# The norm of the last tile split between VectorE and GpSimd, with its halves apart in buffer and output

## What was changed

In the last tile the two halves of 256 positions now lie apart in the buffer `rend` and in the output, each with its 8 blocks in a row; the host puts the order right. All pair sums of the second half are made by VectorE. GpSimd centres and scales five of the sixteen half blocks, blocks 6 and 7 of the first half and 5 to 7 of the second, after VectorE has written its last pair sum; it reads mean and reciprocal root from copies that ScalarE writes to `acc`. VectorE's passes go over 2 or 3 blocks in place of 4, in another order, and seven smaller stores (five from SyncE, two from ScalarE) take the place of four. A small Ln on `warm` is put ahead of ScalarE's squares. The sigmoid of the last tile writes the new layout and waits for both stores of that buffer.

```diff
         def halves(t, k, n, h):
             return t[:, k * N:(k + n) * N].rearrange("p (k n) -> p k n", k=n)[:, :, h * H:(h + 1) * H]
 
-        def over4(t):
-            return bass.AP(t, 0, [[N, 128], [0, 4], [1, H]])
+        def rhalf(k, n, h):
+            return rend[:, h * 4 * N + k * H:h * 4 * N + (k + n) * H]
+
+        def rblocks(k, n, h):
+            return rhalf(k, n, h).rearrange("p (k n) -> p k n", k=n)
+
+        def over(t, n):
+            return bass.AP(t, 0, [[N, 128], [0, n], [1, H]])
+
+        def over_acc(first, n):
+            return bass.AP(acc, first, [[2 * N, 128], [0, n], [1, H]])
 
         mean4 = bass.AP(psm, 0, [[N, 128], [0, 4], [1, N]])
         rstd4 = bass.AP(psq, 0, [[N, 128], [0, 4], [1, N]])
...
                     if t < T and j < 3:
                         for k in ((0, 1), (2, 3, 4), (5, 6, 7))[j]:
                             load_y1(t, k)
-            yl = yt[LAST].rearrange("p (k n) -> p k n", k=NB)
-            for h in range(2):
-                for j in range(2):
-                    sp.wait_ge(s_end_app, 2 * h + j + 1)
-                    sp.dma_start(out=yl[:, 4 * j:4 * j + 4, cols(h)],
-                                 in_=halves(rend, 4 * j, 4, h)).then_inc(s_end_out, 16)
+            def store_end(h, lo, hi, count):
+                first = h * 4 * N + lo * H
+                sp.wait_ge(s_end_app, count)
+                sp.dma_start(out=yt[LAST][:, first:first + (hi - lo) * H],
+                             in_=rhalf(lo, hi - lo, h)).then_inc(s_end_out, 16)
+
+            store_end(0, 0, 2, 1)
+            store_end(0, 2, 4, 2)
+            store_end(0, 4, 6, 3)
+            store_end(1, 0, 2, 4)
+            store_end(1, 2, 5, 5)
             for i in range(2):
                 for h in range(2):
                     sp.wait_ge(s_yo[i][h], 16 * (T // 2 - i))
-            sp.wait_ge(s_end_out, 64)
+            sp.wait_ge(s_end_out, 5 * 16)
+            sp.wait_ge(s_end_outg, 2 * 16)
 
         @block.gpsimd
         def _(g):
...
             def res_half(j):
                 h, k = j // 8, j % 8
                 g.wait_ge(s_om, 8 * LAST + j + 1)
-                zb = half(rend, k, h)
-                g.tensor_tensor(out=zb, in0=zb, in1=half1(k, h), op=ALU.add).then_inc(s_res, 1)
-
-            def pair_half(h, k):
-                g.wait_ge(s_res, 8 * LAST + 8 * h + 4 + k + 1)
-                g.tensor_tensor(out=half(zs, k, h), in0=half(rend, k, h), in1=half(rend, 4 + k, h),
-                                op=ALU.add).then_inc(s_zs, 1)
+                g.tensor_tensor(out=rhalf(k, 1, h), in0=rhalf(k, 1, h), in1=half1(k, h),
+                                op=ALU.add).then_inc(s_res, 1)
+
+            def apply_pool(h, lo, n):
+                g.wait_ge(s_end_st, h + 1)
+                g.wait_ge(s_end_mc, h + 1)
+                g.tensor_tensor(out=rblocks(lo, n, h), in0=rblocks(lo, n, h), in1=over_acc(h * H, n),
+                                op=ALU.subtract).then_inc(s_end_subg, 1)
+                g.wait_ge(s_end_rc, h + 1)
+                g.wait_ge(s_end_subg, h + 1)
+                g.tensor_tensor(out=rblocks(lo, n, h), in0=rblocks(lo, n, h), in1=over_acc(N + h * H, n),
+                                op=ALU.mult).then_inc(s_end_appg, 1)
 
             for h in range(2):
                 for k in range(NB - h):
                     res_half(8 * h + k)
-                    if h == 1 and 4 <= k < 6:
-                        pair_half(h, k - 4)
+            g.wait_ge(s_zsv, 8)
+            apply_pool(0, 6, 2)
+            apply_pool(1, 5, 3)
 
         @block.scalar
         def _(a):
...
                 t, k = n // 8, n % 8
                 gidx = 24 * t + 8 + k
                 a.wait_ge(s_grp, gidx + 1)
+                if t == LAST:
+                    a.wait_ge(s_yo[t % 2][0], 16 * (t // 2))
+                    a.wait_ge(s_yo[t % 2][1], 16 * (t // 2))
+                    a.activation(out=rend[:, :].rearrange("p (h k n) -> p h k n", h=2, k=NB)[:, :, k, :],
+                                 in_=bank[gidx % 6][:, :].rearrange("p (h n) -> p h n", h=2),
+                                 func=AF.Sigmoid).then_inc(s_r, 1)
+                    return
                 if t >= 2:
                     a.wait_ge(s_yo[t % 2][k // 4], 16 * (t // 2))
                 a.activation(out=blk(rb[t % 2], k), in_=bank[gidx % 6][:, :], func=AF.Sigmoid).then_inc(s_r, 1)
...
                 if s in Q_FIRST:
                     rstd(Q_FIRST[s])
 
+            a.activation(out=warm[:, :], in_=eps[:, :], func=AF.Ln)
+
             def square_half(h, k, n, added, count):
                 a.wait_ge(added, count)
                 if h == 0 and k == 0:
                     a.wait_ge(s_stat, 2 * T - 1)
-                a.activation(out=halves(zqb, k, n, h), in_=halves(rend, k, n, h), func=AF.Square).then_inc(s_zq, 1)
+                a.activation(out=halves(zqb, k, n, h), in_=rblocks(k, n, h), func=AF.Square).then_inc(s_zq, 1)
 
             def statistics(h):
                 a.wait_ge(s_end_st, h + 1)
                 a.activation(out=endv[:, cols(h)], in_=pm[h][:, 0:H], func=AF.Square).then_inc(s_end_sq, 1)
+                if h == 0:
+                    a.wait_ge(s_zqs, 2 * T - 1)
+                a.activation(out=acc[:, h * H:(h + 1) * H], in_=pm[h][:, 0:H], func=AF.Copy).then_inc(s_end_mc, 1)
                 a.wait_ge(s_end_var, h + 1)
                 a.activation(out=endv[:, cols(h)], in_=endv[:, cols(h)], func=AF.Ln,
                              bias=eps[:, 0:1]).then_inc(s_end_ln, 1)
                 a.wait_ge(s_end_ln, h + 1)
                 a.activation(out=pq[h][:, 0:H], in_=endv[:, cols(h)], func=AF.Exp,
                              scale=-0.5).then_inc(s_end_rs, 1)
+                a.activation(out=acc[:, N + h * H:N + (h + 1) * H], in_=endv[:, cols(h)], func=AF.Exp,
+                             scale=-0.5).then_inc(s_end_rc, 1)
 
             for k in range(0, NB, 2):
                 square_half(0, k, 2, s_res, 8 * LAST + k + 2)
...
             square_half(1, 6, 1, s_res, 8 * LAST + 8 + 7)
             square_half(1, 7, 1, s_rend, 1)
             statistics(1)
+            for h, lo in ((0, 6), (1, 5)):
+                a.wait_ge(s_end_appg, h + 1)
+                a.dma_start(out=yt[LAST][:, h * 4 * N + lo * H:(h + 1) * 4 * N],
+                            in_=rhalf(lo, NB - lo, h)).then_inc(s_end_outg, 16)
 
         @block.vector
         def _(v):
...
                 h, k = j // 8, j % 8
                 v.wait_ge(s_r, 8 * LAST + k + 1)
                 v.wait_ge(s_grp, 24 * LAST + 16 + j + 1)
-                zb = half(rend, k, h)
-                v.tensor_tensor(out=zb, in0=zb, in1=bank[(24 * LAST + 16 + j) % 6][:, 0:H],
+                v.tensor_tensor(out=rhalf(k, 1, h), in0=rhalf(k, 1, h), in1=bank[(24 * LAST + 16 + j) % 6][:, 0:H],
                                 op=ALU.mult).then_inc(s_om, 1)
 
             def variance_half(h):
...
                 v.tensor_tensor(out=endv[:, cols(h)], in0=pq[h][:, 0:H], in1=endv[:, cols(h)],
                                 op=ALU.subtract).then_inc(s_end_var, 1)
 
-            def centre_half(h, j):
-                zb = halves(rend, 4 * j, 4, h)
-                v.tensor_tensor(out=zb, in0=zb, in1=over4(pm[h]), op=ALU.subtract).then_inc(s_end_sub, 1)
-
-            def scale_half(h, j):
+            def centre_half(h, lo, n):
+                v.wait_ge(s_end_mc, h + 1)
+                v.tensor_tensor(out=rblocks(lo, n, h), in0=rblocks(lo, n, h), in1=over(pm[h], n),
+                                op=ALU.subtract).then_inc(s_end_sub, 1)
+
+            def scale_half(h, lo, n, count):
                 v.wait_ge(s_end_rs, h + 1)
-                v.wait_ge(s_end_sub, 2 * h + j + 1)
-                zb = halves(rend, 4 * j, 4, h)
-                v.tensor_tensor(out=zb, in0=zb, in1=over4(pq[h]), op=ALU.mult).then_inc(s_end_app, 1)
-
-            def pair_first(k):
-                v.wait_ge(s_res, 8 * LAST + 4 + k + 1)
-                if k == 0:
+                v.wait_ge(s_end_sub, count)
+                v.tensor_tensor(out=rblocks(lo, n, h), in0=rblocks(lo, n, h), in1=over(pq[h], n),
+                                op=ALU.mult).then_inc(s_end_app, 1)
+
+            def pair_half(h, k):
+                v.wait_ge(s_res, 8 * LAST + 8 * h + 4 + k + 1)
+                if h == 0 and k == 0:
                     v.wait_ge(s_stat, 2 * T - 1)
-                v.tensor_tensor(out=half(zs, k, 0), in0=half(rend, k, 0), in1=half(rend, 4 + k, 0),
+                v.tensor_tensor(out=half(zs, k, h), in0=rhalf(k, 1, h), in1=rhalf(4 + k, 1, h),
                                 op=ALU.add).then_inc(s_zsv, 1)
 
             for j in range(6):
                 gated_half(j)
             for j in range(6, 10):
                 gated_half(j)
-                pair_first(j - 6)
+                pair_half(0, j - 6)
             gated_half(10)
             variance_half(0)
             gated_half(11)
```

(41 more changed lines are left out.)

## The computation

```python
x = _layernorm(x + _L0_attn_ref(x, ...), axis=-1)   # scan layer
# channel mixing: r = sigmoid(xr @ Wr.T), k_act = square(relu(xk @ Wk.T))
# out = r * (k_act @ Wv.T)
x = _layernorm(x + out, axis=-1)
def _layernorm(x, axis=-1, eps=1e-5):
    m = jnp.mean(x, axis=axis, keepdims=True)
    v = jnp.var(x, axis=axis, keepdims=True)
    return (x - m) / jnp.sqrt(v + eps)
```

## The kernel as it stood

| what | value |
|---|---|
| median of 3 runs | 721.79 us (721.48 to 722.23) |
| the profiled execution's own time | 720.96 us |
| span of its slowest core | 719.3 us (the cores: 715.6 to 719.3) |
| PE busy | 693.6 us, 96% |
| DVE (VectorE) busy | 506.7 us, 70% |
| ACT (ScalarE) busy | 439.8 us, 61% |
| POOL (GpSimd) busy | 372.9 us, 52% |

### Its profile

One profiled execution on the slowest core, in us unless ns is written; L12 is line 12 of the kernel. 1 busy time (PEld: TensorE's weight loads), 2 busy tenths in 40 slices (PEclk: granted clock), 3 DMA queues, 4 the chain that ended last, 5 costly groups with the idle time before them and its releaser, 6 DMA issues.

```text
span 719.3 us, 11820 instructions; the slowest of 8 cores (715.6 to 719.3 us)
## 1 busy us (share of the span) xinstructions
PE 693.6 (96%) x3209; PEld 320.1 (45%) x3271; DVE 506.7 (70%) x504; ACT 439.8 (61%) x664; POOL 372.9 (52%) x387
## 2 busy tenths in 40 slices
PE   7899999999999999999999999999999999999993
PEld 3344444444443444444444444444444444444472
DVE  3544566596968778788977768486775848778467
ACT  0344344837374664675859595794949669495753
POOL 0684768759495888768570613416061241605232
PEclk9999999999999999999999999999999999999997
DMA  8899007477749388934133340605124060421123
GB/s 242 163 165 174 5 1 108 90 213 131 205 64 261 106 174 225 248 78 167 45 127 109 115 121 15 220 1 182 53 95 142 1 234 1 153 82 59 60 118 117
DMA packets 41391, 87.58 MB, mean 122 GB/s; under 512 B 3696, under 2 KB 5744, under 8 KB 39536
## 3 DMA queue, kind: packets, MB, share of 16 engines
q1 hardware_dynamic: 31584, 68.74, 29.4%
q0 software_dynamic: 9744, 18.09, 16.4%
HBM read 71.35 MB, written 33.55 MB: 146 GB/s over the span
## 4 chain that ended last, share of the span: by engine, by line
PE 81%; DVE 5%; issue 5%; POOL 4%; DMA 2%; SPq 1%; ACT 1%; DVEq 0%; POOLq 0%; ACTq 0%
PE b L811 43%; PE b L787 34%; POOL zs L344 2%; DMA wrb<-xt 2%; PE b L845 1%; PE psm L820 1%; DVE z L605 1%; DMA wgb<-wg 1%; SPq L230 1%; DVE zq L614 1%; DVE acc L619 1%; POOL aa L321 1%; DVE wkb L605 1%; PE psq L822 1%; DVE zqs L623 1%
## 5 line engine op out<-in xcount | busy, mean ns | idle before, releaser
L589 DVE TENSOR_TENSOR_SCAN z<-aa,carry,sg 128x512 f32<-128x512 f32 x48 | 73.4, 1529 | 53.9 <-POOL carry L328 35.8
L811 PE MATMUL b<-kab,wob 128*128 128x512 bf16 x439 | 97.4, 379 | 0.5
L350 POOL TENSOR_TENSOR r<-r,y1a 128x512 f32<-128x512 f32 x32 | 37.1, 1183 | 110.9 <-DVE r L654 110.9
L787 PE MATMUL b<-xbf,wgb 128*128 128x512 bf16 x370 | 89.4, 383 | 4.2 <-DMA wgb<-wg 2.2
L787 PE MATMUL b<-xbf,wvb 128*128 128x512 bf16 x364 | 88.0, 381 | 0.9 <-DVE sg L577 0.3
L787 PE MATMUL b<-xbf,wdb 128*128 128x512 bf16 x370 | 88.2, 379 | 0.4
L460 ACT ACTIVATE rl<-b 128x512 f32<-128x512 f32 x64 | 37.9, 594 | 74.4 <-PE b L811 62.6
L321 POOL TENSOR_SCALAR aa<-aa 128x512 f32<-128x512 f32 x64 | 44.6, 696 | 61.4 <-ACT aa L427 58.6
L421 ACT ACTIVATE sg<-b,bpk_s 128x512 f32<-128x512 f32 x64 | 44.0, 687 | 47.2 <-PE b L787 24.9
L427 ACT ACTIVATE aa<-b,bpk_s 128x512 f32<-128x512 f32 x64 | 44.1, 689 | 46.1 <-PE b L787 45.0
L350 POOL TENSOR_TENSOR r<-r,z 128x512 f32<-128x512 f32 x24 | 27.8, 1181 | 83.5 <-DVE r L654 83.5
(11 more groups left out here) (124 smaller groups left out, 1236.5 us busy)
## 6 DMA issues: line engine op xcount, KB each, us to landing
yt<-r SPq DMA_DIRECT2D x14, 1024.0 KB, 5.1
xres<-xt SPq DMA_DIRECT2D x48, 256.0 KB, 4.4
y1d<-z SPq DMA_DIRECT2D x12, 1024.0 KB, 5.5
z<-y1d SPq DMA_DIRECT2D x32, 256.5 KB, 6.4
y1a<-y1d SPq DMA_DIRECT2D x24, 256.5 KB, 6.3
xbf<-xt POOLq DMA_DIRECT2D x16, 256.0 KB, 8.2
y1a<-xt SPq DMA_DIRECT2D x8, 256.0 KB, 6.5
wrb<-xt SPq DMA_DIRECT2D x8, 256.0 KB, 12.2
```

Of the source, the lines that this page charges most:

```text
L350: g.tensor_tensor(out=zb, in0=zb, in1=y1now(t, k), op=ALU.add).then_inc(s_res, 1)
L589: v.tensor_tensor_scan(out=zcols(t, k, k + 1), data0=ring(aa, u, 2), data1=ring(sg, u, 2), initial=carry[:, k:k + 1], op0=ALU.mult, op1=AL ...
L787: mm = p.matmul(out=bank[b + gi][:, :], lhsT=wt(w, k, kc), rhs=blk(xin[t % 3], kc), start=(kc == 0), stop=(kc == NB - 1))
L811: mm = p.matmul(out=bank[gidx % 6][:, :], lhsT=wt(w, k, kc), rhs=blk(rhs, kc), start=(kc == 0), stop=(kc == NB - 1))
```

## Expected

From about 706.3 us one chain of VectorE, TensorE, ScalarE and the last store was taken to bound the kernel. Both engines ending 1.0 us earlier plus 0.2 us less landing gave 1.2 us less: 720.6 us, range 719.8 to 721.7.

## Measured

The kernel needs nearly the same time, 0.15% more.

The kernel after takes 722.51 us (median of 20 runs, 722.02 to 724.6) against 721.86 us before on the same chip: ratio 1.0015, 95% interval 1.0008 to 1.0021. By the interval it is slower by 0.6 to 1.5 us, where 1.2 us less was forecast.

A forecast was written before the change was run, and what follows sets the result against it.

The forecast's parts named there:

- VectorE's last pair sum: Before the sum: shorter centring and scaling passes between VectorE's gates end its last sum about 1.1 us earlier, near 708.4 us.
- VectorE was to end near 714.4 us: After the last sum: VectorE still has seven passes and one variance, about 6 us, ending near 714.4 us.
- GpSimd was to end near 714.7 us: After the last sum: GpSimd's four passes, at 1183 ns per 512 columns, take 5.9 us and some waits.
- The way to slower that the forecast gave: After the last sum: VectorE holds GpSimd up, its 2560 columns need 10.0 us, time about 724.5 us; slower given 0.11.
- The last step of the sum: From the engines' last passes to the end: last stores of 384 KB instead of 512 KB land only 0.2 us sooner.

## Looking back

### Why the prediction was wrong

The forecast was 720.6 us (719.8 to 721.7), 1.2 us less than before; measured were 722.51 us against 721.86 us, slower by 0.15% (ratio 1.0015, 95% interval 1.0008 to 1.0021).

Main cause: the program ends when the last store has landed and every engine has closed, and GpSimd's closing drain ends 4.7 to 4.8 us behind GpSimd's last instruction, on every core of every kernel traced here. In the kernel before, GpSimd's last instruction ended at 708.6 us, and the drain was over at 713.3 us, unseen; that the span ends when the last store has landed held there, and does not hold after. The change gave GpSimd passes up to 715.55 us, so its drain ran to 720.3 us, 0.9 us behind the last store's landing (719.4 us), and ended the kernel. The kernel before with one write of one column by GpSimd put behind VectorE's last pass took 1.5 us more (ratio 1.0021), though nothing waited for it. The kernel after with GpSimd's last two passes taken away (the scaling given to VectorE, the centring left out), and its last store issued 0.2 us later, lost the whole slowdown (ratio 0.9996 to the kernel before, in place of 1.0015).

Point by point:

- VectorE's last pair sum was to end about 1.1 us earlier: right in kind; 0.9 us, counted from the last output matmuls. One pair sum took 0.94 us beside a GpSimd add, where another took 0.41 us with GpSimd idle, and the last gate began behind it; these 0.5 us more than cover what is missing.
- VectorE was to end near 714.4 us: right; 714.88 us on a core whose last matmuls began 0.27 us later. Its 512-column pass took 678 ns, for which 0.68 us had been worked out. The prediction counted seven passes behind the last sum, and there are eight (six over 512 columns, two over 768); the 6 us put down for them came out all the same (708.89 to 714.88 us), which is partly luck.
- GpSimd was to end near 714.7 us: 715.55 us, which is 0.6 us late when the 0.27 us are taken off: its passes took 1.27 and 1.8 us, with waits between them, and the first began at 709.16 us.
- The way to slower that the forecast gave, that VectorE holds GpSimd up so that it takes 1998 ns per 512 columns: rightly doubted; 1267 ns beside VectorE's passes that read PSUM. The kernel became slower in another way.
- The last step of the sum, from the two engines' last passes to the end, was to hold only the landing of the last stores, 0.2 us shorter than before: this is the step that failed. It took the last store for the end of the kernel, as it had been, and put behind GpSimd's last pass only its store. The term for GpSimd's own closing was missing: 4.7 us, against some 3.8 us from that pass to the landing of its store. The number stood in the trace of the kernel before, as a drain of 5.5 us that began at 707.8 us, but among instructions that cost nothing while GpSimd ends early.
- An earlier landing was there: all stores had landed 17.1 us into the tail (counted from the start of the last 40 output matmuls) on the mean of the cores, against 17.5 us before, and 16.8 us with all stores issued by SyncE. It was of no use while the drain ended 18.3 us into the tail.

Not settled: what GpSimd's drain does in these 4.7 us. It takes 4.7 to 4.8 us alike behind a write of one column, adds over 256 columns and passes over 768 columns.

### What to carry to other kernels

Before work is moved to an engine at the end of a kernel, look up in the trace how long that engine's closing instructions outlast its last work, and add it to that engine's end. Here GpSimd's last instruction has to end some 4.8 us ahead of the last store's landing to cost nothing; VectorE's closing ended within 0.1 us of its last pass. A sign of it here was that the tails, which had differed by up to 0.9 us from core to core, became alike within 0.1 us: a fixed time had taken the place of the stores at the end.

### What was not expected of the hardware

- GpSimd's closing drain ends 4.7 to 4.8 us behind its last instruction, in all three cases traced (a write of one column, adds over 256 columns, passes over 768); VectorE's ends within 0.1 us of its last pass and SyncE's takes 7 ns.
- A VectorE sum with both inputs in SBUF took 0.94 us beside a GpSimd add, against 0.41 us with GpSimd idle. The Trainium skill, page "GPSIMD Engine Reference", section "8. Key points", says that GpSimd shares its SBUF interfaces with VectorE and that VectorE instructions with two SBUF inputs contend with it; these numbers agree. GpSimd's 512-column passes beside VectorE passes with one input in PSUM took 1267 ns, little more than the 1183 ns of its adds of that width before.
- The first store issued by ScalarE held its queue for 2.55 us (1.8 to 2.9 us on the eight cores), and the second for 0.34 us; no run here says why.
